# First pass of a fused time-mix and mixture-of-experts block: two of four low parts of h computed by DVE instead of Pool

## The diff under test

The low parts of quarters 0 and 1 of h leave Pool's list, where they stood between the first two sends of a step and `g_low(i, 0)`, and enter DVE's list behind `low_w(i)` (the split of a chunk of expert weights) and ahead of `product(i - 2, 2)`. They have a semaphore of their own, `first_hlo_ready`; `hlo_ready` now counts two quarters per sequence. The waits of `outer`, `late_outer`, `product` and `late_product` follow. Quarters 2 and 3 stay on Pool.

```diff
             def outer(s, half):
                 if half == 0:
-                    pe.wait_ge(hlo_ready, (s + 1) * Q)
+                    pe.wait_ge(first_hlo_ready, (s + 1) * 2)
+                    pe.wait_ge(hlo_ready, (s + 1) * 2)
...
             def product(s, q):
                 dve.wait_ge(silu_ready, s * Q + q + 1)
-                wait(dve, hlo_ready, (s - 1) * Q + q + 1)
+                if q < 2:
+                    wait(dve, first_hlo_ready, (s - 1) * 2 + q + 1)
+                else:
+                    wait(dve, hlo_ready, (s - 1) * 2 + q - 1)
...
+            def first_h_low(s, q):
+                if not inside(s, SEQS):
+                    return
+                dve.wait_ge(hhi_ready, s * Q + q + 1)
+                dve.tensor_tensor(h_lo[:, q, :], h[q][:, :], h_hi[:, q, :].bitcast(F32), ALU.subtract)\
+                    .then_inc(first_hlo_ready, 1)
...
             def body(i, par):                     # DVE
                 low_w(i)
+                first_h_low(i - 2, 0)
+                first_h_low(i - 2, 1)
                 product(i - 2, 2)
...
             def finish():                         # DVE
                 invert(LAST, 1, slice(0, T // 2))
+                first_h_low(THIRD, 0)
+                first_h_low(THIRD, 1)
                 product(THIRD, 2)
...
             def body(i, par):                     # Pool
                 send(i - 2, par, 0, (0, 1))
-                h_low(i - 2, 0)
-                h_low(i - 2, 1)
                 g_low(i, 0)
                 send(i - 2, par, 0, (2,))
                 g_low(i, 1)
                 h_low(i - 2, 2)
...
             def finish():                         # Pool
                 inverse_std(LN_X1, SECOND, 0)
-                h_low(THIRD, 0)
-                h_low(THIRD, 1)
                 make_nobody()
```

More of the change, by code:

```diff
@@ L338, in first_pass @@
         hlo_ready = sem("hlo_ready")
+        first_hlo_ready = sem("first_hlo_ready")
         late_hlo_ready = sem("late_hlo_ready")
@@ L1367, in late_product @@
                 if s == SECOND:
-                    dve.wait_ge(hlo_ready, (s - 1) * Q + q + 1)
+                    dve.wait_ge(*((first_hlo_ready, (s - 1) * 2 + q + 1) if q < 2 else (hlo_ready, (s - 1) * 2 + q - 1)))
                 else:
```

## The computation

```python
x = x + layernorm(attn(layernorm(x)))     # k, v, r projections of mixed/shifted x; then
                                          # out = (a + e^(u+k) v) / (b + e^(u+k)), a, b: running sums over time
                                          # attn = (sigmoid(r) * out) @ Wo.T
x = x + layernorm(ffn(layernorm(x)))      # 8 experts, top 2 by softmax, plus a shared expert:
z = (silu(xt @ ws1.T + bs1) * (xt @ ws3.T + bs3)) @ ws2.T + bs2   # shared expert, inner width 512
```

## Baseline

| | |
|---|---|
| median of 3 runs | 1131.29 us |
| profiled execution | 1132.31 us, span 1130.5 us |
| granted TensorE clock, mean | 0.939 |
| PE busy | 984.4 us, 87% |
| DVE busy | 888.5 us, 79% |
| ACT (ScalarE) busy | 561.3 us, 50% |
| POOL (GpSimd) busy | 775.8 us, 69% |
| h_lo on POOL (L1540) | x56, 72.1 us, 1301 ns each |

### Its profile

How to read it: one execution, slowest core, us unless ns; L and a number is a source line. 1 busy time by engine, 2 the same in 40 slices (tenths; PEclk the granted TensorE clock), 3 DMA queues, 4 the chain that set the end, 5 groups by cost and what they waited for, 6 DMA issues and landing times. The chain is left out here.

```text
span 1130.5 us, 23289 instructions
## 1 busy us (share of the span) xinstructions
PE 984.4 (87%) x6344; PEld 872.8 (77%) x6344; DVE 888.5 (79%) x2225; ACT 561.3 (50%) x1020; POOL 775.8 (69%) x790
## 2 busy tenths in 40 slices
PE   3658999999999999999998985999999999998452
PEld 3546788878887888888787875989998999998331
DVE  6698989988998899889889562767776777776486
ACT  4354566556645755565565432434444344443365
POOL 2354877787678777877877771757776676666588
PEclk9779999999999999999999996999999999999555
DMA  5231452344235324533441474797668869786797
GB/s 193 66 114 54 136 165 88 123 145 138 89 127 162 116 93 135 172 104 105 137 140 52 139 222 147 148 277 119 112 113 212 210 120 221 180 200 122 211 393 311
DMA packets 108661, 172.72 MB, mean 153 GB/s; under 512 B 13869, under 2 KB 76744, under 8 KB 108360
## 3 DMA queue, kind: packets, MB, share of 16 engines
q1 hardware_dynamic: 76120, 119.68, 32.5%
q0 software_dynamic: 27744, 36.72, 18.4%
q10 hardware_dynamic: 4752, 15.80, 3.6%
HBM read 173.53 MB, written 76.86 MB: 221 GB/s over the span
## 5 line engine op out<-in xcount | busy, mean ns | idle before, releaser
L1947 POOL DMA_INDIRECT sum_y<-e_y,e_row_at x142 | 224.5, 1581 | 43.0 <-issue 38.3
L1781 PE MATMUL e_h_ps<-e_z_hi,w_room 128*128 128x256 f32 x1136 | 217.1, 283 | 12.4 <-DMA w_room<-w_split 11.1
L1781 PEld LDWEIGHTS e_h_ps<-e_z_hi,w_room 128*128 128x128 f32 x1136 | 180.9, 190 | 16.3 <-issue 13.1
L1825 ACT ACTIVATE e_act_h<-e_h_ps,w_room 128x256 f32<-128x256 f32 x142 | 67.5, 475 | 195.0 <-PE e_h_ps L1781 164.9
L1781 PE MATMUL e_h_ps<-e_z_lo,w_room 128*128 128x256 f32 x568 | 159.7, 281 | 0.0
L1548 POOL DMA_INDIRECT slots_x<-f_xf,f_at x120 | 129.0, 1075 | 33.8 <-issue 33.8
L1797 PE MATMUL e_y_ps<-w_room,e_h_hi 128*128 128x256 f32 x568 | 117.9, 291 | 1.6 <-DVE e_h_lo L1871 1.1
L1864 DVE SCALAR_TENSOR_TENSOR e_h<-e_h_ps,w_room,e_act_h 128x256 f32<-128x256 f32 x142 | 68.3, 483 | 65.0 <-ACT e_act_h L1825 62.8
L1121 DVE RECIPROCAL f_den<-f_den 128x256 f32<-128x256 f32 (+1 forms) x49 | 109.2, 2234 | 0.5
L1781 PEld LDWEIGHTS e_h_ps<-e_z_lo,w_room 128*128 128x128 f32 x568 | 107.8, 190 | 0.0
L643 PE MATMUL f_h_ps<-f_f_hi,f_w_hi 128*128 128x512 f32 x224 | 92.1, 411 | 5.1 <-DVE f_h_room L1154 2.8
(11 more groups left out here) (296 smaller groups left out, 3013.7 us busy)
## 6 DMA issues: line engine op xcount, KB each, us to landing
w_room<-w_split SPq DMA_DIRECT2D x73, 512.0 KB
w_room<-w_split SPq DMA_DIRECT2D x71, 514.0 KB
w_room<-w_split ACTq DMA_DIRECT2D x69, 512.0 KB
rows_room<-slots_x SPq DMA_DIRECT2D x71, 260.0 KB
f_x_in<-x SPq DMA_DIRECT2D x16, 512.0 KB, 5.2
f_x_res<-x SPq DMA_DIRECT2D x16, 512.0 KB, 4.6
x_dram<-f_x_room SPq DMA_DIRECT2D x16, 512.0 KB, 2.9
sum_y<-f_y SPq DMA_DIRECT2D x32, 256.0 KB, 2.2
```

Source lines behind the costliest of these rows:

```text
L1781: last = pe.matmul(h_ps[q][:, which, :], w13(p, q, part)[:, which, c, :], z[p % 2][:, c, :], start=(n == 0), stop=(n == 5))
L1825: act.activation(act_h[q][:, :], h_ps[q][:, 0, :], ACT.Silu, bias=bias(p, 0, q)).then_inc(silu_ready, 1)
L1947: pool.indirect_dma_start(out=dst[:, :], out_offset=bass.IndirectOffsetOnAxis(ap=row_at[p][:, j:j + 1], axis=0), in_=y[p][:, j, :], in_off ...
```

## A guess before measuring

TensorE (PE) was taken to bound the first pass; 13 steps x (0.66 + 0.66 - 0.1) gave 16 us at most, of which 13 us was taken, so 1118 us was forecast, range 1108 to 1130 us.

## Measured

New time over old: 0.9847, so faster.

The changed kernel took 1112.67 us (median of 4 runs, 1109.51 to 1113.09) against 1131.16 us (median of 4) for the kernel before: a ratio of 0.9847, 95% interval 0.9809 to 0.9886, or 18.5 us less (12.9 to 21.6). Its profiled execution took 1112.33 us, span 1110.5 us.

The account below looks back on a forecast made before the run.

Parts of the forecast that it names:

- Main cause: In each first-pass step DVE stands until Pool is through; taking 2.54 us off Pool gains DVE 1.32 us.
- Where it comes from: PE's waits before the second transpose and before the token count both go, 0.66 us a step each.
- What DVE pays: Two subtractions, 1.38 us, placed where DVE idles 1.3 us for ScalarE's silu; 0.1 us sticks out, less than PE's slack.
- The size: Over 13 steps, 16 us less at most; 13 us taken, as part of one wait stays and last steps differ.
- The strongest way to the other side: DVE's new subtractions meet Pool's LayerNorm operations, lose 1.2 us each step, delay projections: 1137 us; slower by over 0.5% 0.10.

## Looking back

### Why the prediction held, and what it sized wrongly

The change took two subtractions of 128x512 off Pool, just ahead of its low part of g, and put them on DVE behind the split of a weight chunk. The forecast was 1118 us (1108 to 1130); the kernel took 1112.67 us against 1131.16 us, ratio 0.9847 (0.9809 to 0.9886).

- **Main cause: right.** DVE's operations no longer stand until Pool's are through, and so PE waits less for what they make. The prediction said this, and that an earlier low part of g is worth nothing by itself. In the traces DVE's gate product (the multiplication that makes g) went from 2.01 to 0.69 us and `below` (a small subtraction ahead of the mask of chosen experts) from 2.30 to 1.05 us. PE's waits for the results, 7.3 us each in 11 steps, went to none (before the second transpose of the shared expert's input) and to 2.0 us (before the count of tokens, which reads the mask). With two useless subtractions put back into Pool's list at the old place and the rest of the change kept, the kernel took 1135.61 us, 0.5% more than before the change (ratio 1.0047, 1.0015 to 1.0078). So all of the gain is Pool's shorter list. The Trainium skill (SBUF — State Buffer, SBUF: two separate sides) says that a DVE instruction with two SBUF inputs and a GpSimd instruction that reads SBUF exclude each other and whoever starts first holds the port to its end. The traces agree on who waits, as the 0.69 us product took 2.01 us; but it stood through the Pool instruction that it had met and through the whole of the next one.
- **Where it comes from: right in kind, wrong in shares.** The sum gave both waits 0.66 us a step. With the low parts of quarters 2 and 3 nearly left out on Pool, which leaves the gate product at 2.01 us and only brings forward Pool's num and den (the two additions that hold `below`), a step took 37.67 us against 38.60 us: 0.93 us of the 1.27 us that the change saves (its step is 37.33 us). Once the mask comes sooner, because Pool's whole queue does, the freed gate product adds 0.34 us. Freed alone it brings nothing: with one useless subtraction behind the second low part of g, the gate product took 0.69 us, but PE's wait before the count grew from 0.66 to 1.45 us a step. The steps in which TensorE kept its full clock took 38.52 to 38.73 us, as before the change; in seven of twelve the clock fell to 1.2 GHz behind that wait, they took 39.68 us or more, and the kernel took 1138.06 us.
- **What DVE pays: right.** The prediction had the two subtractions fall into DVE's idle 1.3 us before a silu-product. With Pool relieved in the same way and nothing given to DVE, the kernel took 1113.43 us and a step 37.31 us, the same as with the change.
- **The size: too small, and this is the step that missed.** The sum was 13 steps x (0.66 + 0.66 - 0.1) = 16 us at most, and 13 us was forecast, as part of one wait should stay and the last steps have other orders. The measured gain is 18.5 us, with an interval of 12.9 to 21.6 us, so the timings alone hardly tell it from 13 us. The traces do: the step is 1.27 us shorter, 13 x 1.27 = 16.5 us, and 15.7 us of gain had come by the first silu of the expert stage. The term that was mis-sized is the price of a wait. It was read off the list as 0.66 us, and removing the one before the count alone saved 0.93 us a step. Part of that wait did stay, as was expected: 0.2 us a step by the list, 0.49 us by the spacing of the matmuls around it. That 1.22 us in the sum is so near the measured 1.27 us is partly luck: waits priced too low, and one of them taken to go wholly, offset each other. What lies between 15.7 and 18.5 us no run ties to the change: the expert stage, whose code is the same, took 344.9 us from first to last silu in the trace before, and 339.5 to 343.2 us in the five others.
- **The strongest way to the other side did not come about, though the collision is real.** It feared that DVE's new work would lose 1.2 us to Pool's small LayerNorm operations. They do collide, but Pool lost: its operations of 0.20 and 1.02 us took 0.64 and 1.34 us, and the group of four 1.1 us more in all. This cost the step nothing, as Pool had just been relieved of 2.54 us (37.33 us a step, against 37.31 us with nothing given to DVE). With Pool as full as before, in the kernel with two useless subtractions at the old place, these started 0.5 us later in the step than the two low parts of h had, the gate product stood 2.50 us and not 2.01, and PE's wait before the second transpose was 12.7 us and not 7.3. That this delay is the whole of the 0.5% by which it came out slower than the kernel before is argued, not shown.

### What to carry to other kernels

When DVE and Pool both stream from SBUF, look for DVE operations that take much longer than their usual time and end when a Pool operation ends: the work to move is Pool's, and the gain is read from what waits behind DVE. Follow the whole queue of the relieved engine, since an operation many places on (here num and den, 15 us behind the work that was moved) may be the one that is in the way. Where the critical engine has two waits in series on one chain, freeing the first alone can merely lengthen the second: here 0.66 us and 0.66 us became none and 1.45 us. Price a wait by the spacing of the work on either side of it, not by the idle time in the list (0.86 us against 0.59 us).

### What the runs showed of the hardware that was not expected

- A DVE operation held by Pool did not get in between two Pool operations that follow at once. `below` stood through the rest of num and all of den, 2.2 to 2.4 us in each of the twelve steps of the kernel before between 130 and 560 us, and the gate product through the end of one subtraction and all of the next, 2.0 to 2.3 us. The issue of an indirect DMA by Pool did not hold it: the gate product took 0.69 us at 306.53 with such an issue from 306.15 to 307.13.
- The other way round Pool did get in. Its operation of 0.20 us that started at 299.39 ended at 300.03 (0.64 us), while DVE's pair of subtractions of 128x512, from 299.29 to 300.57, had its second one still to run to its end.
- The DVE operation held need not have two SBUF inputs: a CAST of 128x8 stood 2.74 us in the same way, until Pool's den ended.
- Waits of PE of 1.38 to 1.48 us, in an otherwise busy stretch at the full clock, were followed by about 3 us at 1.2 GHz in seven of twelve steps, and by no fall in the other five. Waits of 0.5 to 0.8 us, two in a step (the kernel before), and waits of 1.05 to 1.46 us with one of 0.7 to 0.9 us (the kernel with the filler at the old place) were followed by no fall between 120 and 540 us.
